# Both ends of a sparse two-layer graph kernel ordered anew, on eight cores

## The edit

At the beginning the first loads and constants stand behind the jump into each engine's main body; x @ W0 has three PSUM banks in place of four; ScalarE loads its table of the exponential at once; both engines take the reach and the 0/1 form of the first own columns ahead of the weights; the early list comes up to two groups sooner in the program; the late list keeps the row comparison of the early 8 tiles and makes only the other 20; x lies where the own columns lay, so that the third record may be gathered before the last own columns are read. At the end the short last chunk is taken in round 5 and the full ones after it move up by one round; the last record's second half comes in two gathers, so it is handled in three pieces; and the order of chains, scores and attention around it is new (`halves_apart` is the same for round 10).

```diff
...
-XW_BANK, XW_BANKS = 2, 4
+XW_BANK, XW_BANKS = 2, 3
...
+def place(r):
+    return r if r < REC_SLOTS or r >= LEAST else LAST if r == REC_SLOTS else r - 1
+def pieces_of(k):
+    return 3 if k == LAST else 2
+def pieces_before(k):
+    return 2 * k + (k > LAST)
 
 
 FIRST_SCORES = 4
...
-        own_in = arena[:, 0:IN_SLOTS * NB * OWN].rearrange("p (s b i) -> p s b i", s=IN_SLOTS, b=NB)
-        xt_sb = arena[:, IN_SLOTS * NB * OWN:IN_SLOTS * NB * OWN + N].bitcast(F32)
+        xt_sb = arena[:, 0:N].bitcast(F32)
+        own_in = arena[:, N:N + IN_SLOTS * NB * OWN].rearrange("p (s b i) -> p s b i", s=IN_SLOTS, b=NB)
...
+                column = place(k)
+                where = bass.IndirectOffsetOnAxis(ap=index[:, column:column + 1], axis=0)
                 pool.indirect_dma_start(rec_in(k)[:, 0:REC_FIRST], None, rec_first[:, :], where, **bound).then_inc(
                     rec_landed[s], 16)
-                pool.indirect_dma_start(rec_in(k)[:, REC_FIRST:REC], None, rec_rest[:, :], where, **bound).then_inc(
-                    rest_landed[s], 16)
-
-            pool.wait_ge(norm_consts, 2)
+                if k == LAST:
+                    pool.wait_ge(end_index_ready, 2)
+                    quarters = rec_rest[:, :].rearrange("n (h c) -> (n h) c", h=2)
+                    bound = dict(bounds_check=2 * N - 1, oob_is_err=False)
+                    for half, landed in enumerate((rest_landed[s], end_landed)):
+                        where = bass.IndirectOffsetOnAxis(ap=end_index[:, half:half + 1], axis=0)
+                        pool.indirect_dma_start(rec_in(k)[:, REC_FIRST + half * HALF // 2:REC_FIRST + (half + 1) * HALF // 2],
+                                                None, quarters, where, **bound).then_inc(landed, 16)
+                else:
+                    pool.indirect_dma_start(rec_in(k)[:, REC_FIRST:REC], None, rec_rest[:, :], where, **bound).then_inc(
+                        rest_landed[s], 16)
 
...
+                pool.wait_ge(own01_ready, NQ - 2)
+                pool.wait_ge(xw_made, NQ)
+                gather(EARLY)
                 pool.wait_ge(own01_ready, NQ)
-                pool.wait_ge(xw_made, NQ)
                 pool.wait_ge(mask_ready, OT)
-                for k in range(EARLY, REC_SLOTS):
+                for k in range(EARLY + 1, REC_SLOTS):
                     gather(k)
...
+            nc.scalar.preload_act_table(ACT.Exp)
+
+            def first_part():
+                act.wait_ge(w_landed, 16)
+                nc.scalar.activation(w0_abs, w0t_sb[:], ACT.Abs).then_inc(x_top_ready, 1)
...
+                first_part()
+                find_reached(0)
                 act.wait_ge(ones_ready, 1)
                 act.wait_ge(scale_ready, 1)
-                for q in range(XW_BANKS):
-                    high_part(q)
-                for i in range(NQ - 1):
+                for i in range(1, NQ - 1):
+                    for q in ((2 * i - 2, 2 * i - 1) if i < 3 else (i + 1,)):
+                        high_part(q)
                     find_reached(i)
-                    if i + XW_BANKS < NQ:
-                        high_part(i + XW_BANKS)
 
             def chain_project(c):
...
+                pe.wait_ge(x_top_ready, 2)
+                nc.tensor.matmul(bound_ps, x_top_rows, w0_abs, start=True, stop=True).then_inc(bound_made, 1)
                 pe.wait_ge(w1_landed, 16)
                 nc.tensor.matmul(wa_ps, w1t_sb, a_sb, start=True, stop=True).then_inc(wa_made, 1)
-                pe.wait_ge(x_top_ready, 2)
-                nc.tensor.matmul(bound_ps, x_top_rows, w0_abs, start=True, stop=True).then_inc(bound_made, 1)
                 pe.wait_ge(consts, 2)
                 pe.wait_ge(ones_ready, 1)
                 pe.wait_ge(w1_ready, 1)
-                for q in range(XW_BANKS, NQ):
+                for q in (3, 4):
                     project_group(q)
-                for i in range(NQ - 1):
-                    if i == NQ - 2:
-                        number_slots(1, NK)
+                own_group(0)
+                number_slots(0, EARLY_GROUPS * NB)
+                for q in (5, 6):
+                    project_group(q)
+                own_group(1)
+                list_nodes(0, EARLY_GROUPS * NB, EARLY)
+                project_group(7)
+                for i in range(2, NQ - 2):
                     own_group(i)
-                    if i == EARLY_GROUPS - 1:
-                        number_slots(0, EARLY_GROUPS * NB)
-                    elif i == EARLY_GROUPS:
-                        list_nodes(0, EARLY_GROUPS * NB, EARLY)
-                own_group(NQ - 1)
+                number_slots(1, NK)
+                for i in range(NQ - 2, NQ):
+                    own_group(i)
...
+            def last_parts(k, attended, last):
+
+                earlier, later = chains_of(k)
+                turn(k, range(NQ // 2), 0)
+                chain_turn(earlier)
+                chain_project(earlier)
+                pe.wait_ge(summed, OT + k - 1)
+                pe.wait_ge(copied_first, k + 1)
+                sum_groups(k, range(NQ // 2))
+                turn(k, range(NQ // 2, NQ * 3 // 4), 1)
+                turn(k, range(NQ * 3 // 4, NQ), 2)
+                pe.wait_ge(copied_mid, 1)
+                sum_groups(k, range(NQ // 2, NQ * 3 // 4))
+                pe.wait_ge(copied_last, k + 1)
+                sum_groups(k, range(NQ * 3 // 4, NQ))
+                chain_turn(later)
+                attend(attended, 0, last)
+                chain_project(later)
 
             def attend(c, first, last):
 
                 pe.wait_ge(prob_ready, c + 1)
...
-                for first in range(0, tiles, LIST_TILES):
+                for first in range(late * EARLY_GROUPS * NB, tiles, LIST_TILES):
...
+                constants()
                 scale_part()
                 early_tiles = EARLY_GROUPS * NB
-                for q in range(XW_BANKS):
-                    low_part(q)
-                for i in range(NQ - 1):
+                for i in range(2):
                     find_reached(i)
                     own_binary(i)
-                    if i + XW_BANKS < NQ:
-                        low_part(i + XW_BANKS)
                     if i == EARLY_GROUPS - 1:
                         flag_nodes(0, early_tiles)
-                    elif i == EARLY_GROUPS:
-                        place_nodes(0, early_tiles, EARLY)
-                    elif i == EARLY_GROUPS + 1:
+                    for q in (2 * i, 2 * i + 1):
+                        low_part(q)
+                place_nodes(0, early_tiles, EARLY)
+                for i in range(2, NQ - 1):
+                    find_reached(i)
+                    own_binary(i)
+                    if i + 2 < NQ:
+                        low_part(i + 2)
+                    if i == EARLY_GROUPS:
                         index_nodes(0, EARLY)
 
                 flag_nodes(1, NK)
 
...
-                nc.vector.tensor_scalar(mask[:, OT + k], rec_in(k)[:, 0:OWN], 0.0, valid[:, k:k + 1],
+                nc.vector.tensor_scalar(mask[:, OT + k], rec_in(k)[:, 0:OWN], 0.0, valid[:, column:column + 1],
                                         ALU.is_gt, ALU.mult, saturate=False).then_inc(mask_ready, 1)
+                if k == LAST:
+                    scores(OT + k - 3, None)
+                end = HALF + (N - HALF) // (pieces_of(k) - 1)
                 dve.wait_ge(rest_landed[k % REC_SLOTS], 16 * (k // REC_SLOTS + 1))
-                nc.vector.tensor_scalar(a01[:, k % 2, HALF:N].bitcast(F8), adj[:, HALF:N], 1.0, -1.0, ALU.is_equal,
+                nc.vector.tensor_scalar(a01[:, k % 2, HALF:end].bitcast(F8), adj[:, HALF:end], 1.0, -1.0, ALU.is_equal,
                                         ALU.mult, saturate=False).then_inc(binned, 1)
+                if k == LAST:
+                    dve.wait_ge(end_landed, 16)
+                    nc.vector.tensor_scalar(a01[:, k % 2, end:N].bitcast(F8), adj[:, end:N], 1.0, -1.0, ALU.is_equal,
+                                            ALU.mult, saturate=False).then_inc(binned, 1)
 
             def far_parts(last):
...
+                if r == LAST:
+                    weighed_now = weighed_now[1:]
+                elif r < count:
+                    for c in weighed_now:
+                        scores(c, OT + count - 1)
                 for c in there(sums_of(r), count):
                     chain_sums(c)
+                if r == LAST or r >= count:
+                        scores(c, OT + count - 1)
```

More of the change, by code:

```diff
@@ L66 @@
 HALF = N // 2
+LEAST = 12
+LAST = LEAST - 1
 def sums_of(r):
@@ L91, in scores_of @@
     first = 2 * (r - FIRST_SCORES)
-    return [] if r < FIRST_SCORES else [first, first + 1] if first < OT + CAUGHT_UP else [OT + r - 3]
+    if r < LAST:
+        return [] if r < FIRST_SCORES else [first, first + 1] if first < OT + CAUGHT_UP else [OT + r - 3]
+    return [OT + r - 3, OT + r - 2] if r == LAST else [OT + r - 2]
```

(154 more changed lines are left out.)

103 lines of the change are left out of this document (61 added, 42 removed).

## The computation

```python
# x [4096, 128], adj [4096, 4096] int32, about 5 ones in a row (symmetric, with the diagonal)
a = (adj == 1)
agg = (a @ x) / a.sum(1, keepdims=True)
x = layernorm(x + agg @ W0.T + b)                   # layer 0, for every node
Wh = x @ W1
e = leaky_relu((Wh @ a1)[:, None] + (Wh @ a2)[None, :], 0.2)
att = softmax(where(adj > 0, e, -9e15), axis=1)
x = layernorm(x + elu(att @ Wh))                    # layer 1
```

## Where the time went without the edit

| what | value |
|---|---|
| time, median of 3 (lowest to highest) | 157.53 us (156.95 to 158.74) |
| span of the profiled execution, its slowest core | 157.8 us (cores 150.8 to 157.8) |
| busy: PE, DVE, ACT, POOL | 116.6, 117.9, 65.3, 63.1 us |
| moved by the software queue (the gathers) | 27.32 MB |
| DMA rate in slices 8 to 15 of 40 (from 27.6 us on, 3.9 us each) | 343, 297, 311, 108, 153, 315, 291, 332 GB/s |
| DMA rate in slices 31 to 34 (from 118.3 us on) | 319, 328, 160, 0 GB/s |
| scale of x @ W0 known; ScalarE's first use of it | 20.0 us; 21.6 us |

### One profiled run, no edit

How to read it: one execution, slowest core, us unless ns; L and a number is a source line. 1 busy time by engine, 2 the same in 40 slices (tenths; PEclk the granted TensorE clock), 3 DMA queues, 4 the chain that set the end, 5 groups by cost and what they waited for, 6 DMA issues and landing times.

```text
span 157.8 us, 2735 instructions; the slowest of 8 cores (150.8 to 157.8 us)
## 1 busy us (share of the span) xinstructions
PE 116.6 (74%) x903; PEld 102.3 (65%) x903; DVE 117.9 (75%) x302; ACT 65.3 (41%) x187; POOL 63.1 (40%) x68
## 2 busy tenths in 40 slices
PE   0019509976999289689479599999999989995800
PEld 0019409964788267478368479899998969994800
DVE  5166148599999898999595497898897689827592
ACT  4000053999700030364624715647274353556211
POOL 4000000200481087898838167969605134311012
PEclk9999985899599759999968959999999999998675
DMA  3899889999249999999999999999999840000002
GB/s 52 282 292 319 230 221 364 343 297 311 108 153 315 291 332 350 325 356 308 341 342 335 338 330 340 339 335 321 344 351 319 328 160 0 4 0 0 0 0 69
DMA packets 6070, 38.85 MB, mean 246 GB/s; under 512 B 860, under 2 KB 1500, under 8 KB 2140
## 3 DMA queue, kind: packets, MB, share of 16 engines
q0 software_dynamic: 3456, 27.32, 51.5%
q1 hardware_dynamic: 2016, 10.68, 21.5%
q10 hardware_dynamic: 576, 0.59, 1.6%
HBM read 40.11 MB, written 0.26 MB: 256 GB/s over the span
## 4 chain that ended last, share of the span: by engine, by line
issue 23%; DMA 22%; DVE 18%; POOL 18%; PE 10%; ACT 5%; SPq 1%; ACTq 1%; POOLq 1%; DVEq 0%
DMA early_rec<-rec_rest,index 16%; DMA arena<-xt 6%; POOL arena L410 5%; POOL arena L412 4%; DVE own L865 4%; PE ps L737 4%; PE ps L719 3%; DVE weights L919 3%; POOL xb L450 2%; POOL early_rec L410 2%; DVE reach L872 2%; ACT xparts L486 2%; POOL rstd L422 2%; DVE xparts L858 1%; POOL early_rec L412 1%
## 5 line engine op out<-in xcount | busy, mean ns | idle before, releaser
L719 PE MATMUL ps<-xparts,a01t 128*128 128x257 f16 x384 | 51.6, 285 | 2.8 <-ACT a01t L534 2.7
L719 PEld LDWEIGHTS ps<-xparts,a01t 128*128 128x128 fp8e5 x384 | 39.0, 102 | 9.7 <-issue 2.2
L422 POOL TENSOR_TENSOR rstd<-vare,minus_half 128x1 f32<-128x1 f32 x16 | 23.1, 1492 | 31.0 <-DVE vare L985 31.0
L534 ACT ACTIVATE a01t<-ps 128x512 f32<-128x512 f32 x24 | 13.7, 597 | 29.2 <-PE ps L705 28.8
L619 PE MATMUL ps<-w0t_sb,arena 128*128 128x128 f32 x64 | 12.4, 382 | 15.6 <-issue 11.2
L619 PEld LDWEIGHTS ps<-w0t_sb,arena 128*128 128x128 f32 x64 | 12.0, 294 | 15.8 <-issue 15.8
L705 PE MATMUL ps<-ident,a 128*128 128x128 f32 x96 | 14.8, 288 | 7.9 <-DVE a L1003 5.3
L630 PE MATMUL ps<-xparts,own 128*128 128x257 f16 x128 | 16.7, 292 | 2.2 <-DVE own L865 2.2
L705 PEld LDWEIGHTS ps<-ident,a 128*128 128x128 f32 x96 | 11.4, 147 | 9.5 <-DVE a L1003 6.6
L630 PEld LDWEIGHTS ps<-xparts,own 128*128 128x128 fp8e5 x128 | 13.0, 104 | 5.1 <-DVE own L865 2.6
L497 ACT ACTIVATE a<-arena 128x512 int8<-128x512 int32 x21 | 13.0, 619 | 2.9 <-issue 2.7
(11 more groups left out here) (132 smaller groups left out, 204.1 us busy)
## 6 DMA issues: line engine op xcount, KB each, us to landing
arena<-own_t SPq DMA_DIRECT2D x8, 1024.0 KB, 14.7
arena<-xt SPq DMA_DIRECT2D x4, 512.0 KB, 8.0
x_own_sb<-x_own ACTq DMA_DIRECT2D x1, 256.0 KB, 14.7
w_all_sb<-w_all ACTq DMA_DIRECT2D x1, 129.0 KB, 11.2
out<-arena SPq DMA_DIRECT2D x1, 128.0 KB, 1.8
out<-arena ACTq DMA_DIRECT2D x1, 128.0 KB, 2.0
arena<-rec_first,index POOLq DMA_INDIRECT x6, 22.6
arena<-rec_rest,index POOLq DMA_INDIRECT x6, 23.7
```

Source lines behind the costliest of these rows:

```text
L422: nc.gpsimd.tensor_tensor(rstd[:, c % OT:c % OT + 1], vare[:, c % OT:c % OT + 1], minus_half[:, 0:1], ALU.pow).then_inc(rstd_ready, 1)
L534: nc.scalar.activation(a01t[:, k % 2, half * N // 8:(half + 1) * N // 8].bitcast(F32), ps[:, 2 + half, :], ACT.Copy).then_inc(copied, 1)
L719: mm = nc.tensor.matmul(ps[:, 4 + k % 2, 0:XW], a01t_tiles[:, k % 2, q, :, b], xparts[:, q * NB + b, :], start=(q == 0 and b == 0), stop=( ...
```

## Measured

The edit saved 3.6% of the run time.

| | before | after |
|---|---|---|
| time, median (lowest to highest) | 158.12 us (156.95 to 158.74) | 152.43 us (151.53 to 154.02) |
| ratio after / before | | 0.9636, 95% interval 0.9567 to 0.9705 |
| spans of the eight cores | 150.8 to 157.8 us | 144.8 to 151.3 us |
| first gather issued, earliest to latest core | 37.7 to 41.6 us | 32.5 to 36.3 us |
| end of the last sum, latest core | 141.3 us | 136.9 us |

Times are medians of all executions, while the ratios, the differences taken from them and the mean spans over several executions leave out those in which the cores of a die ran slower; the profiled execution of the kernel with the held gathers (third experiment) is one of these, so only times up to 56 us are read from it.

A forecast was written before the change was run, and what follows sets the result against it. DMA engines were taken to bound the kernel from 55 to about 130 us, with TensorE full from 100 to 128 us; 157.5 - 4.5 (beginning) - 4.5 (end) - 0.5 (new order) = 148.0 us, range 144.5 to 152.5 us.

The forecast's parts named there:

- a closed gap in the stream of records at the beginning: Between 40 and 55 us: gathers follow the own columns without a gap, gaining 4.5 of 5.1 us idle on the DMA engines.
- the term for the end: Last rounds: with the short record in round 5, data allow over 7 us; TensorE lacks slack, so 4.5 us counted.
- The order behind the last sum: After the last sum: the new order gives 0.5 us more; normalization and store stay as they are.
- The comparison of the late list: At the beginning: the late list loses 8 of 28 tiles of its 3.4 us comparison, 1.0 us.
- The late first loads feared for the other side: At the start: jumps delay first loads by 2 us; with TensorE taking up neither gain, 159.5 us; slower 0.03.

The follow-up runs named there:

- third experiment: The whole change, but the two early gathers also wait until the seventh own group is 0/1; 160.18 us, ratio 1.0049 to the kernel before.

## Review

### Why the prediction was right about the side and the beginning, and wrong about the end

The forecast was 148.0 us, 9.5 us less: 4.5 us from a closed gap in the stream of records at the beginning, 4.5 us from the chunk order and the last record in three pieces, 0.5 us from the order behind. Measured were 152.43 us, 5.7 us less than the 158.12 us of the kernel before. It lies inside the range of 144.5 to 152.5 us by luck, 0.07 us from its edge. In what follows a round is the work on one gathered record of 128 nodes (counted from 0), the last sum is TensorE's sum of the last record, and the mean span is the span of a core, averaged over the eight.

**The main cause is the beginning.** With the changed beginning and the old end the kernel took 153.76 us, ratio 0.9661, beside 0.9636 for the whole change: 5.4 of 5.8 us (of the mean span, 4.6 of 6.7 us). And within the beginning it is the start of the gathers: with the whole change and only the two early gathers held until 40.7 to 43.8 us, the ratio was 1.0049, so the whole gain was gone (the first gathers then go out 1.1 us later than in the kernel before, in the median of the cores). The chain is: the scale is known at 16.4 in place of 19.9 us, the early list comes ahead of most of the weights, the early index is there at 29.8 in place of 39.6 us, so the first gather goes out at 32.5 to 36.3 in place of 37.7 to 41.6 us, and the late index is there 5 us sooner, before the early records run out. The DMA share from 40 to 55 us rises from 0.66 to 0.97. This term of the prediction was right in its mechanism and 0.9 us too small.

**What failed is the term for the end, "TensorE can't take up all of the 5 us by which records come sooner; I count 4.5 us".** Next to nothing of it shows in the time. With the end changed alone 1.8 us were gained, part or all of it by first gathers that went out 2.0 us sooner; on top of the changed beginning the new end gave 0.4 us; and with the chunks put back in the order of the list the whole change lost 0.2 us, less than the noise. Two things stand in place of the 4.5 us. On a core whose TensorE is full, a round of 6.59 us without idle time is 6.59 us however early its record lies in the buffer: on the slowest core after the change the last pieces of the last record lay there for some 10 us before VectorE took them. And the term was read from one core, where the time is that of the slowest of eight. On the mean of the eight cores the new end did count: the mean span is 149.6 us with the changed beginning alone, 149.6 us with the whole change in list order, and 147.5 us with the whole change. Five cores lost their late waits for records and needed 46.2 us each from round 5 to the last sum, in place of 46.5 to 49.1 us with the list order; the three that gather most bytes kept theirs.

**Two walls stand close together.** With the change, TensorE sets the pace from round 5 on on the cores with fewer bytes to gather, and the landing of records on the cores with most (cores 1, 2 and 7, which still wait 5.5 to 7.9 us for records from 80 us on). In the profiled execution the slowest core of each kind needs 151.3 and 150.8 us. Taking 2.7 us of attention out of TensorE gave 0.3 us, taking 2.1 MB out of the gathers gave 1.0 us, both together 2.9 us; the sum of the single ones is lower, but within the noise of about 1% for each. The prediction had no place for the second wall.

**The slowest core also carries a delay from before round 5.** In the profile after, cores 0, 3, 4 and 6, which gather about as much, end their last sum at 130.4 to 132.2 us, core 5 at 136.9 us. In round 3 its TensorE stood idle for 2.64 us behind a record that had not landed, and then eight matmuls took 1.93 in place of 1.06 us at a granted clock of 0.50; that round took 12.7 us beside 7.6 to 7.9 us on the four others. The slowest core of the kernel before shows the same in its round 3: 2.44 us idle, then 1.70 us for eight such matmuls, and 11.1 us for the round:

```profile
79.23 0.66 PE L705 MATMUL ps<-ident,a 128*128 128x128 f32 x4 [2.44 <-DVE a L1003]
...
82.38 1.70 PE L719 MATMUL ps<-xparts,a01t 128*128 128x257 f16 x8
```

Which core ends last differs from one execution to the next; why it was this one is open.

**The order behind the last sum was worth more than the 0.5 us forecast, and gave it back ahead of it.** From the last sum to the end of the span most cores needed 15.4 us before (three 16.5 to 16.6 us) and all need 14.3 to 14.4 us after, 1.0 us or more. But on each of the eight cores TensorE now waits three times for the copy of a turned chain (0.85 and 0.74 us in rounds 10 and 11, 0.37 us behind the last sum), where before it had no such wait ahead of the last sum and 0.4 us behind it. From the start of round 10 to the last sum it is 13.3 us on the slowest core, before 12.5 us. The line of the waits of the kernel after, from 100 to 142 us, core 5:

```profile
PE ps L758 <- ACT x1t L557: 2.0, 3, 0.9
```

**The comparison of the late list** shrank from 3.40 to 2.13 us, 1.3 us where 1.0 us was counted. The late first loads feared for the other side cost nothing that shows: the first load is issued at 0.95 us, before at 0.80 us.

The Trainium skill's "Perfetto Trace Analysis", section Optimization Strategy, says that a kernel can have several regimes in which the most-contended engine changes. This case agrees and adds that it changes between cores too: from 60 to 90 us the DMA share is 0.98 to 1.01 on all eight, and from 90 to 123 us TensorE is busy for 33.0 of 33 us on core 5, but for 30.1 us on core 1.

### What to carry to other kernels

Where an engine works round after round without idle time, data that come sooner are worth nothing there, so give such a term zero and not a half; only what moves the first of these rounds, or takes work out of them, counts. Ask first on which cores it does so: here the new end, on top of the new beginning, took 2.1 us off the mean span and 0.4 us off the time, which is the slowest core's. When eight cores with unlike loads set one time, look at the waits of all of them: the wall behind the one that is moved may stand on another core, and an experiment that moves both is the way to see it. And a change that reorders small chains around a full engine should be charged with the waits that it puts in front as well as those that it takes from behind.

### What the runs showed of the hardware that was not expected

In the kernel before, ScalarE sat idle for 1.5 to 3.3 us on every core after its first instruction on the own columns, waiting for nothing that the profile shows. Its line on the slowest core:

```profile
27.37 0.63 ACT L497 ACTIVATE a<-arena 128x512 int8<-128x512 int32 x1 [2.70 <-issue]
```

With the change there is no such gap on any core. The Trainium skill's "Runtime: NRT & Kernel Launch", section Instruction fetch mechanics, says that a taken branch to code not yet at hand stops an engine until that code is fetched. Whether this gap is that, no run here shows, and the jumps moved ahead of the loads aren't shown to be the cure: with the end changed alone, where the loads stay ahead of the jump, ScalarE's gap was gone from all cores too, while on two of them (2 and 7) its first use of the scale came 3.2 and 3.3 us after the scale was known (0.2 to 1.1 us on the others). The repeated closing rounds that the end cuts from seven to three make the program shorter, so code has moved in both; this was not taken apart.

TensorE's clock also made part of the end. In the kernel before, slowest core, TensorE was busy for 1.93 of the 3.7 us ahead of the last attention; then the granted clock was 0.62 on average, between its levels of 1.2 and 2.4 GHz, and the 24 matmuls took 4.48 us:

```profile
144.90:149.40 4.50, 4.50 (x27) 4.30 (x25) 2.16 (x11) 1.58 (x6) 0.00 (x0) 0.62 0.00 0
```

After the change it was busy for 2.63 of the 3.0 us ahead of them, the clock stayed at 1.00, and they took 2.88 us:

```profile
139.90:142.90 3.00, 3.00 (x27) 2.82 (x26) 2.23 (x11) 1.36 (x5) 0.00 (x0) 1.00 0.00 0
```

Of the difference of 2.2 us behind the last sum between these two cores, 1.6 us is this. It isn't a property of the new order alone: on five of the eight cores of before the stretch behind the last sum has the short length of 15.4 us.
